# Attended tokens and output in the free half of bank 5, output projection one batch step later

### What is the reference?

```python
def _L0_attn_ref(x, Wqkv, Wout, bout):          # within patches of interleaved tokens
    ...
    dots = jnp.einsum('brhsd,brhtd->brhst', q, k) * scale
    attn = jax.nn.softmax(dots, axis=-1)
    out = jnp.einsum('brhst,brhtd->brhsd', attn, v)
    ...
    return x_pad[:, :Nq, :] @ Wout.T + bout

def _L1_attn_ref(x, ...):                       # causal, with relative positions
    ...
    scores = (scores + jnp.einsum('bhqd,qkd->bhqk', Qh, rel_k)) / scale
    scores = jnp.where(causal[None, None], scores, -1e9)
    attn = jax.nn.softmax(scores, axis=-1)
    out = jnp.einsum('bhqk,bhkd->bhqd', attn, Vh) + jnp.einsum('bhqk,qkd->bhqd', attn, rel_v)
    return out.transpose(0, 2, 1, 3).reshape(B, S, E) @ W_o + b_o

x = x + _L0_attn_ref(_layernorm(x), ...)
...
x = x + _L1_attn_ref(_layernorm(x), ...)
```

### What does the change do?

The transposed attended tokens and the output go to the upper half of bank 5. ScalarE's copy, the output projection and the addition for element n-1 are done early in step n; only the last step does its own at its end. The transposes of the attended tokens go behind those of the next element's query stacks. The scores of which the maxima are taken no longer wait for the addition; the shifted projection (causal attention) and the stacks that use bank 5 do. The first two steps are taken out of the loop. At each stage's start the statistics of token groups 1 to 3 go behind the first projection and its split, and the normalisation of element 1 goes ahead of the special scores.

```diff
         first()
-        with eng.Fori(0, B // 2 - 1) as i:
+        for n in range(2):
+            step(n, n, True, True)
+        with eng.Fori(1, B // 2 - 1) as i:
...
         def first():                                   # VectorE
             normalise(0)
-            for g in range(1, T // GROUP):
-                self.spread.vector(dve, g)
...
             split(0, 0, front)
+            normalise(1)
             special_scores(0, 0, front)
-            normalise(1)
+            for g in range(1, T // GROUP):
+                self.spread.vector(dve, g)
...
             some(1)
+            late()
             if with_front:
                 project(n + 1, 1 - b, 0, front)
...
-            project_and_maximise(n + 1, 1 - b, with_max, with_front, lambda: finish(n, 0, back))
+            late = (lambda: None) if isinstance(n, int) and n == 0 else (lambda: add(n - 1))
+            project_and_maximise(n + 1, 1 - b, with_max, with_front, lambda: finish(n, 0, back), late)
...
-            add(n)
+            if not with_max:
+                add(n)
...
         def step(n, b, with_max, with_front):          # ScalarE
             special(n, b)
             shifted_queries(n)
+            if not (isinstance(n, int) and n == 0):
+                turned(n - 1)
             if with_front:
                 normed(n + 2)
             exponentials(n)
             if with_front:
                 stacked(n + 2, b, range(4))
-            turned(n)
+            if not with_max:
+                turned(n)
...
             if self.rel:                               # TensorE, project
+                if tt == 0 and not (isinstance(n, int) and n < 3):
+
+                    pe.wait_ge(self.added.sem, self.added.at(n - 3, 1))
                 ins = mm(net.bank[5][:, 0:2 * D], net.xnTb[:, tt * P:(tt + 1) * P], w["qkv"][:, D:3 * D],
...
+                if g == 1 and not (isinstance(n, int) and n < 3):
+
+                    pe.wait_ge(self.added.sem, self.added.at(n - 3, 1))
...
                 pe.wait_ge(self.qkT.sem, self.qkT.at(n, 4))
-                if not (isinstance(n, int) and n == 0):
-
-                    pe.wait_ge(self.added.sem, self.added.at(n - 1, 0))
...
             pe.wait_ge(self.attended.sem, self.attended.at(n, 2))
+            if not (isinstance(n, int) and n + 2 >= B):
+
+                pe.wait_ge(self.qkT.sem, self.qkT.at(n + 2, 4))
             for tt in range(TPB):
-                ins = nc.tensor.transpose(net.bank[0][:, tt * P:(tt + 1) * P], net.att[:, tt, :], net.ident[:, :])
+                ins = nc.tensor.transpose(net.bank[5][:, S + tt * P:S + (tt + 1) * P], net.att[:, tt, :],
+                                          net.ident[:, :])
...
-                y = net.bank[1][:, tt * D:(tt + 1) * D]
+                y = net.bank[5][:, S + tt * D:S + (tt + 1) * D]
...
             key_scores(n, b, 0)
+            if not (isinstance(n, int) and n == 0):
+                output(n - 1)
             if with_front:
                 project(n + 2, 0)
...
-            turn_attended(n)
             if with_max:
                 shifted_queries(n + 1, 1 - b)
-            output(n)
+            turn_attended(n)
+            if not with_max:
+                output(n)
```

More of the change, by code:

```diff
@@ L1286, in add @@
             xt = net.x[:, at, :]
-            v.tensor_tensor(xt, net.bank[1][:, 0:S].rearrange("p (a d) -> p a d", a=TPB), xt,
+            v.tensor_tensor(xt, net.bank[5][:, S:2 * S].rearrange("p (a d) -> p a d", a=TPB), xt,
                             ALU.add).then_inc(self.added.sem, 1)
@@ L1318, in first, with project_and_maximise @@
             values(0, 0)
-        def project_and_maximise(n, b, with_max=True, with_front=True, then=lambda: None):
+        def project_and_maximise(n, b, with_max=True, with_front=True, then=lambda: None, late=lambda: None):
             most = len(self.units)
@@ L1419, in turned @@
             act.wait_ge(self.oT_psum.sem, self.oT_psum.at(n, 1))
-            self.permute(nc.scalar.copy, net.oT[:, :], net.bank[0][:, 0:S], back=True).then_inc(self.oT.sem, 1)
+            self.permute(nc.scalar.copy, net.oT[:, :], net.bank[5][:, S:2 * S], back=True).then_inc(self.oT.sem, 1)
         def first():
```

### Where does the old version spend its time?

The page is one execution under the profiler, slowest core; times in us unless marked ns, Lnnn a source line. Parts: engine busy times, 40 slices in busy tenths (PEclk is TensorE's granted clock), DMA queues, the critical chain, the costliest instruction groups (busy, mean ns, idle before and its releaser), DMA issues.

```text
span 1160.1 us, 22892 instructions
## 1 busy us (share of the span) xinstructions
PE 883.5 (76%) x7803; PEld 685.4 (59%) x7803; DVE 705.1 (61%) x2219; ACT 465.0 (40%) x808; POOL 213.8 (18%) x248
## 2 busy tenths in 40 slices
PE   3599946676664999459899944687888767989992
PEld 3388823444452888449788832344445446878881
DVE  6577666777746666783344436788888545334442
ACT  1133314666631333434355521355555532444550
POOL 7200010000010000157233321000000023713331
PEclk9999965999975999759999986789999866989997
DMA  8960000000000000001400020000000000130003
GB/s 241 291 105 0 1 1 1 2 0 0 1 1 1 1 0 1 1 6 53 111 22 22 21 81 1 1 2 1 0 0 0 1 1 22 54 99 20 23 22 112
DMA packets 43402, 38.28 MB, mean 33 GB/s; under 512 B 6047, under 2 KB 36134, under 8 KB 43328
## 3 DMA queue, kind: packets, MB, share of 16 engines
q1 hardware_dynamic: 38784, 28.84, 9.7%
q0 software_dynamic: 4544, 8.47, 2.2%
HBM read 22.59 MB, written 15.61 MB: 33 GB/s over the span
## 4 chain that ended last, share of the span: by engine, by line
PE 50%; DVE 26%; issue 8%; ACT 6%; POOL 5%; DMA 3%; DVEq 0%; SPq 0%; ACTq 0%; POOLq 0%
PE bank L1039 7%; PE banks0to L534 6%; POOL l_ffn_sorted L903 5%; PE banks0to L542 5%; PE bank L553 4%; PE banks0to L1002 4%; PE banks0to L1003 3%; PE bank L1025 3%; PE banks0to L1004 3%; DVE score_max L1240 3%; PE bank L1477 2%; PE banks0to L1457 2%; PE banks0to L1462 2%; DVE ln_stats L174 2%; PE bank L1486 1%
## 5 line engine op out<-in xcount | busy, mean ns | idle before, releaser
L776 DVE TENSOR_TENSOR hidden<-silu_gate,banks0to 128x512 f32<-128x512 f32 x110 | 75.5, 688 | 174.9 <-PE banks0to L1004 174.9
L1409 ACT ACTIVATE normed_T<-banks0to 128x1024 f32<-128x1024 f32 x80 | 82.1, 1026 | 110.0 <-PE banks0to L1462 109.9
L940 ACT COPY hidden<-bank 128x512 f32<-128x512 f32 x110 | 64.7, 588 | 142.3 <-PE bank L1025 142.3
L1039 PE MATMUL bank<-l_w,hidden 128*128 (+1 forms) x880 | 117.8, 277 | 3.0 <-ACT hidden L940 3.0
L1039 PEld LDWEIGHTS bank<-l_w,hidden 128*128 128x128 f32 x880 | 110.5, 194 | 13.3 <-issue 3.8
L1240 DVE TENSOR_REDUCE score_max<-banks0to 128x8 f32<-128x1024 f32 x80 | 97.8, 1223 | 24.8 <-PE banks0to L1462 21.2
L909 POOL DMA_INDIRECT l_ffn_results<-normed_T,stacks_and_choice x78 | 76.7, 983 | 176.2 <-DVE normed_T L798 170.2
L189 POOL TENSOR_TENSOR ln_rstd<-ln_var_eps,minus_half 128x4 f32<-128x4 f32 x24 | 24.6, 1026 | 412.0 <-DVE ln_var_eps L182 412.0
L421 DVE SCALAR_TENSOR_TENSOR expert_sum<-bank,gate,expert_sum 128x128 f32<-128x128 f32 x224 | 62.9, 344 | 36.0 <-PE bank L553 36.0
L534 PE MATMUL banks0to<-stacks_and_choice,l_w 128*128 128x128 f32 x512 | 77.8, 297 | 0.0
L934 ACT ACTIVATE silu_gate<-banks0to 128x512 f32<-128x512 f32 x110 | 65.8, 598 | 27.9 <-PE banks0to L1004 25.0
(11 more groups left out here) (240 smaller groups left out, 1809.6 us busy)
## 6 DMA issues: line engine op xcount, KB each, us to landing
l_ffn_sorted<-empty_row SPq DMA_DIRECT2D x2, 2535.0 KB, 22.8
stacks_and_choice<-l_ffn_sorted SPq DMA_DIRECT2D x26, 195.0 KB, 4.5
l_w<-in_L_ffn_w_e SPq DMA_DIRECT2D x2, 2048.0 KB, 12.9
stacks_and_choice<-l_ffn_results SPq DMA_DIRECT2D x8, 512.0 KB, 5.6
l_w<-in_L_ffn_w SPq DMA_DIRECT2D x1, 2048.0 KB, 10.6
l_ffn_results<-normed_T,stacks_and_choice POOLq DMA_INDIRECT x78, 2.3
x_tokens<-in_L_attn_x SPq DMA_DIRECT2D x4, 256.0 KB, 3.9
l_ffn_sorted<-stacks_and_choice,row_places POOLq DMA_INDIRECT x64, 2.3
```

What stands on the lines that cost most here:

```text
L776: v.tensor_tensor(net.hidden[:, i % 2, :], net.sil[:, i % 2, :], net.bank[2 + i % 2], ALU.mult).then_inc(self.gated.sem, 1)
L1039: ins = mm(net.bank[5 + i % 2][:, 0:D], net.hiddenT[:, i % 2, f, :], w2, start=(f == 0), stop=(f == FT - 1))
L1409: nc.scalar.activation(net.pT[:, i % 2, :, :], net.scores[:, 1], ACT.Exp).then_inc(self.exps.sem, 1)
```

### How long did it take before?

| what | us |
|---|---|
| runs: median (lowest to highest) | 1163.5 (1159.11 to 1166.86) |
| profiled execution, its own time | 1162.2 |
| span of the profile | 1160.1 |
| TensorE busy | 883.5 |
| VectorE busy | 705.1 |
| ScalarE busy | 465.0 |
| VectorE idle before the addition to x, 16 times | 36.1 |

### Did it help?

Faster: a run takes 1.3% less time than it did.

The kernel with the change took 1147.2 us (median of 4 runs, 1145.85 to 1150.81) against 1163.3 us for the kernel before in the same comparison; the ratio is 0.9868, 95% interval 0.9828 to 0.9908. That is 16.1 us less. The profiled execution took 1150.8 us at a span of 1149.0 us, so the two traces differ by 11.1 us of the 16.1.

The account below looks back on a forecast made before the run. VectorE's next need, the qkv projection, was to stay in place behind ScalarE's copies, key scores and the moved output projection. Gains of 2 + 1.5 - 1 = 2.5 us against 1163.5 gave 1161 us, range 1151 to 1168.

Parts of the forecast that it names:

- the wait comes back at the qkv projection: At the seams: of about 32 us of round trips removed, most returns as VectorE's wait for the next qkv projection.
- the one seam that the prediction read in the kernel before: Causal-stage seam where ScalarE's two copies began at 875.66, took 1.96 us, and the qkv projection started at 879.23.
- The 0.1 to 0.3 us that the copies were to gain: At that seam, ScalarE's two copies gain this much without the 0.42 us copy ahead of them.
- the prediction's 877.6: Timeline position in us at which the next step's key scores were to come, ending near 878.5.
- 0.3 us a seam in the patched stage: Patched stage: the chain of copies, then projection, comes some 0.3 us sooner, 2 us over the stage.
- a loss of 1 us over the causal one: Causal stage: a step is worth 0.1 us less to 0.4 us more; the sum counts minus 1 us of gain.
- The new start of the stages: At each stage's start, statistics leave the 1.0 us gap between projection and its read: 1 to 2 us for both.
- The forecast's other branch: Projection hidden behind VectorE's earlier work: half of the idle time goes, time near 1148 us; no chance of its own given.

### Why was the prediction wrong?

The prediction forecast 2.5 us less, 1161 us, and within 1%; the change brought 16.1 us. Two terms of its sum failed: taking two steps out of the loop was put at nothing, and nearly all of the idle time that the change takes off the seam was expected back at the next qkv projection.

The main cause of the gain, about 9 us, is that copy, output projection and addition no longer stand at the seam between two steps. With nothing but the first two steps taken out of the loop the kernel took 1155.5 us; with the output in bank 5 and a step later as well, but the order at each stage's start as before, it took 1146.5 us, at nearly the same median clock of TensorE (0.882 and 0.883). Another 6 us or so came with the steps out of the loop (1155.5 us against 1161.3), which takes four loads of ScalarE's activation table out as well.

**The table loads were missing from the sum.** The prediction treated taking two steps out of the loop as free. The load at the head of the loop took 1.28 us and stood right between ScalarE's copy of the attended tokens and the exponential that starts the next step's chain: at the two turns of the patched loop ScalarE's two copies of the stacks (128x1024 bf16) began 2.54 us after the attended tokens instead of 1.08. A patched step with a turn of the loop in it took 19.87 and 19.98 us, the others 17.99 to 18.00. One exponential of 128x1 ahead of the loop, with the loop as it was, removed all loads inside and took 1153.2 us, so loads were on the path. They were not all of a turn's cost. Without them the same two steps still took 18.49 and 19.47 us against 17.98. Behind both turns of the kernel before, and behind the second one without loads, the granted clock was down to 0.50; behind the first one without loads it stayed at 1.00. So the extra 1.9 us of a turn were the load, something of the turn itself (0.5 us where load and low clock were both absent) and a lower clock. What each is worth in the 5.8 us was not separated. The Trainium skill says, in "ScalarE activation tables: per-element evaluation and per-set limits", section "Table sets in the compiler and the runtime", that the compiler's back end places these loads per block; the traces agree, with six loads in the loops before (one in each turn) and two, ahead of the loops, once an exponential stands there. "ScalarE: Activation LUTs" of the Trainium skill, section "What ACT_TABLE_LOAD costs", gives 1283 ns for the load, which is the 1283 of the rows here. It adds a drain of about 1380 ns, of which these rows show nothing: ScalarE's copy ended at 268.61 us, the load began at 268.62 and ended at 269.90, and the exponential began at 269.92.

**That the wait comes back at the qkv projection was right in kind and wrong in size.** VectorE's wait for the addition fell from 36.1 to 16.3 us and the one for the projection rose by only 6.2. The prediction had the key scores start 3.5 us after the end of the attended tokens and added the whole output projection, 0.71 us, behind them, which put the qkv projection back where it was, 5.17 us after. Measured in the change, with the old start, at a seam of the causal stage:

```profile
861.55 0.29 DVE L1281 TENSOR_TENSOR attended_tokens<-attended_tokens,softmax_sum 128x128 f32<-128x128 f32 x1
...
862.28 0.29 ACT L1407 ACTIVATE special_scores<-special_scores 128x64 f32<-128x64 f32 x1
862.55 1.93 ACT L1401 COPY stacks_and_choice<-bank 128x1024 bf16<-128x1024 bf16 x2
...
864.53 0.61 PE L1465 MATMUL banks0to<-causal_masks,ident_bf 128*128 128x512 bf16 x2 [0.22 <-ACT stacks_and_choice L1401]
...
865.40 0.71 PE L1575 MATMUL bank<-l_wout,attended_T 128*128 128x128 f32 x4
...
865.95 0.81 PE L1485 MATMUL bank<-l_wqkv,normed_T_batch 128*128 128x384 f32 x2
...
867.49 0.43 DVE L1174 TENSOR_TENSOR attention_front<-bank,add_far 128x256 f32<-128x256 f32 x1 [0.79 <-PE bank L1491]
```

The attended tokens end at 861.84. The key scores (864.53) start 2.7 us behind that, because ScalarE's two copies started after 0.7 us and not after the 1.6 us of the one seam that the prediction read in the kernel before: the stack copies ahead of them ended 0.6 us after the attended tokens here and 1.3 us in the seam that was read. Both positions occur in either kernel, and one seam was taken for all. (The 0.1 to 0.3 us that the copies were to gain are not in the prediction's 877.6 either, which is 875.66 plus 1.96.) And the output projection pushes the qkv projection back by 0.55 us (865.40 to 865.95), since its four short matmuls overlap what follows, less than the 0.71 us of its row. In all the qkv projection starts 4.1 us after the attended tokens, or 4.7 to 4.8 us in the later position, where plain seams of the kernel before had 4.7 and 5.2 us. Position for position it starts 0.4 to 0.6 us sooner, where the forecast left it in its place. The order of events was forecast rightly; what was mis-sized are these two terms, the start of the copies and the price of the output projection.

**What stood behind the addition in each engine's list was worth more than forecast.** With only the steps taken out of the loop, one causal seam reads:

```profile
868.40 0.42 DVE L1289 TENSOR_TENSOR x_tokens<-banks0to,x_tokens 128x256 f32 x1 [2.04 <-PE banks0to L1562]
868.75 0.60 DVE L1165 TENSOR_SCALAR normed_pair<-x_tokens,ln_mean_var,ln_rstd 128x128 f32 x2
869.07 0.60 PE L1459 MATMUL banks0to<-causal_masks,ident_bf 128*128 128x512 bf16 x2 [0.81 <-DVE x_tokens L1289]
869.27 1.28 DVE L1229 TENSOR_TENSOR special_values<-kv_self_and_previous,special_scores 128x256 f32<-128x256 f32 x2
...
870.20 0.59 PE L1459 MATMUL banks0to<-causal_masks,ident_bf 128*128 128x512 bf16 x2
...
871.38 1.23 DVE L1242 TENSOR_REDUCE score_max<-banks0to 128x8 f32<-128x1024 f32 x1
...
872.52 0.41 DVE L1174 TENSOR_TENSOR attention_front<-bank,add_far 128x256 f32<-128x256 f32 x1
```

TensorE's first scores wait for the addition (0.81 us idle), and the key scores come behind them at 870.20, 0.93 us after ScalarE's copies were done at 869.27. In the seam with bank and delay they start 0.05 us after the copies (864.48 to 864.53): TensorE did the other scores meanwhile. These 0.9 us pay for the 0.55 us of the output projection, with a rest of 0.3, and the copies' own earlier start gives another 0.3. VectorE's list stood behind the addition too. The last row has no idle time before it, and so had four of the five causal seams of the kernel before: VectorE came to the projection 1.4 to 1.9 us after its start, where 1.4 us is the least that occurs with a wait. So VectorE's own list cost up to 0.5 us there, and the prediction, which took the projection for the only thing that VectorE waits for, had no term for it.

In the patched stage VectorE waits for the projection in either kernel. There the list mattered in another way: the normalisation of the next element stood behind the addition, and the projection waited for it through TensorE's transposes and ScalarE's copy. In the kernel before this was a wait of 0.40 us for that copy right before the projection; with bank and delay the normalisation starts as soon as the attended tokens are done, and the projection starts 3.7 to 3.8 us after them instead of 4.3.

In these traces the five causal seams went from 31.8 to 29.1 us and the five patched ones from 26.4 to 23.4 us, 0.5 to 1.0 us at all but the first of each stage (0.3 less in the patched, 0.3 more in the causal one). The prediction had 0.3 us a seam in the patched stage and, in its sum, a loss of 1 us over the causal one. With 14 seams, a gain of 0.55 us at each would be 7.7 us (an estimate) of the 9.0 measured.

**Was it the bank or the delay?** The delay. With the bank moved, the transposes later and the output still at the end of its own step the kernel took 1177.3 us, and VectorE idled 47.8 us before the 16 additions instead of 36.1; moving the three pieces into the next step took it to 1146.5. The scores freed of the addition gain nothing as long as VectorE and TensorE wait for the output in their own order. Moving the output to bank 5 is what lets it wait for a step without blocking the score banks, so the two belong together.

**The new start of the stages was forecast at 1 to 2 us and is worth nothing measurable**: 1146.1 us with it, 1146.5 without. The patched stage's first reduction came 1.3 us sooner; the causal stage's came 1.2 us later after its first normalisation, as the reduction then waits for the last statistics (1.12 us).

The forecast's other branch, "the projection hidden behind VectorE's earlier work, half of the idle time gone, near 1148 us", had the time nearly right by luck. Its mechanism was not the one: VectorE still waits for the projection (26.0 us in all), and about six of the microseconds came with the steps out of the loop, which it did not count.

One pair of traces shows only 5.8 of the 9 us, a span of 1148.6 us with only the steps taken out against 1142.8 us with bank and delay. That first trace is of the fastest execution of its kernel, whose median is 1155.5 us, at a mean granted clock of 0.893 and with 1.00 behind every patched seam. A second trace of the same kernel (1157.2 us, clock 0.877) has 0.50 at three patched seams, and its ten seams are 9.6 us longer than those with bank and delay instead of 5.7. What stays open is why the clock falls behind a seam in one execution and not in the next, and how the 6 us of the steps out of the loop divide.

### What carries over to other kernels?

Look for activation-table loads inside loops: a load can stand at the head of a loop and run in every turn although the loop needs no other table, and one tiny activation ahead of the loop moves it out (here 8.1 us of 1161, the first load of each stage included). When a wait is removed from a seam, list for each engine what it still has to do between that wait and the next one; if that list was stuck behind the wait too, it now runs in the time that the next wait costs, and only the longest remaining chain counts. Read more than one seam before you take an offset from it, since the same step can sit in two positions. Before you take a difference between two traces, compare their mean granted clocks and where each execution stands among those of its kernel.

### What did the runs show of the hardware?

**The granted clock of TensorE fell in the middle of the attention stages, in some executions of a kernel and not in others.** In two traces of one kernel it was 1.00 and 0.50 (the 2.4 and the 1.2 GHz level) at the same seam, and the two matmuls of the qkv projection took 0.91 and 1.64 us. In the traces with copy, output projection and addition at the seam, it fell to 0.50 behind two (the kernel before), one (the exponential ahead of the loop), none and three (only the steps taken out of the loop, two traces) and three (the output in bank 5 without the delay) of the five patched seams; with the delay, behind one (the change), none (the change again) and none (the change with each stage's start as before). No run varied the clock, or TensorE's idle time, alone.

**At the start of the causal stage the clock also rose at different points.** In the kernel before it was 0.71 from 714 to 718 us and 1.00 from 718 to 722 us; in the kernel with the change it was still 0.50 from 712 to 716 us (the third number from the end):

```profile
718.00:722.00 4.00, 3.36 (x26) 1.60 (x26) 2.20 (x5) 0.75 (x2) 0.00 (x0) 1.00 0.00 0
```

```profile
712.00:716.00 4.00, 3.89 (x16) 2.13 (x17) 2.42 (x10) 0.37 (x1) 3.33 (x4) 0.50 0.02 4
```

The first projection of the second element took 0.91 us in the kernel before and 1.65 us with the change; the second took 0.88 us in both. The new order at the stages' start is not shown to be the reason: the kernel with only the steps taken out has the old one, and its first projection took 1.65 us too.

**A load of the activation table took 1283 ns** in all six places of the loops before. In the turn shown there were 0.02 us between its end and the exponential that needed it.
